# The gate's transposes read x1 instead of its shifted rows, and go first in the two drain steps

### Which function is being tuned?

```python
B, S, D, SC, NH, E = 64, 256, 256, 120, 16, 16
h = layernorm(x)                               # [64, 256, 256]
q = (h @ Wq.T + bq);  k, v = ctx @ Wk.T + bk, ctx @ Wv.T + bv
kv = einsum('bthd,bthe->bhde', k, v)           # 16 heads of 16
att = einsum('bqhd,bhde->bqhe', q, kv) / sqrt(16)
x1 = x + layernorm(att + h) * gamma + beta
h2 = layernorm(x1)
weights = softmax(h2 @ gate_w.T)               # 16 experts
top2_w, top2_idx = top_k(weights, 2)
y = relu(einsum('nh,edh->ned', h2, expert_w) + expert_b)
out = x1 + sum(y[top2_idx] * top2_w)
```

### What does the change do?

The transposes take x1 as their input and wait for x1. In the drain steps (64 and 65) they and the matmuls of zeros behind them stand before the ranks on TensorE, and the copy of the transpose is the first thing in ScalarE's step. VectorE waits for the transposes of two batches earlier before it overwrites an x1 buffer. The gate's weights are unchanged.

```diff
             def transpose_h2(b):
-                pe.wait_ge(s_h2, b.times(1, 1))
+                pe.wait_ge(s_x1, b.times(NT, NT))
                 if b.c >= 1:
                     pe.wait_ge(s_h2t, (b - 1).times(1, 1))
                 for c in range(KC):
                     for t in range(NT):
-                        mm = pe.transpose(ps_h2t[:, c, t, :], rows[:, b.buf(4), t, c * P:(c + 1) * P], ident[:])
+                        mm = pe.transpose(ps_h2t[:, c, t, :], x1[:, b.buf(2), t, c * P:(c + 1) * P], ident[:])
                 mm.then_inc(s_ph2t, 1)
...
                     project_q(s, 0)
+                if draining and (s - 2).exists():
+                    transpose_h2(s - 2)
+                    keep_warm(ps_kv, WARM_H2)
                 if (s - 3).exists():
                     rank_tokens(s - 3)
-                if (s - 2).exists():
+                if not draining and (s - 2).exists():
                     transpose_h2(s - 2)
-                    if draining:
-                        keep_warm(ps_kv, WARM_H2)
...
                 p, b, f, nxt = s - 1, s - 2, s - 3, s + 1
+                draining = s.c >= NB
+                if draining and b.exists():
+                    copy_h2_t(b)
                 if b.exists():
                     inverse_root(2, b)
...
-                if b.exists():
+                if not draining and b.exists():
                     copy_h2_t(b)
...
                 if b.c >= 2:
                     dve.wait_ge(s_h2, (b - 2).times(1, 1))
+                    dve.wait_ge(s_ph2t, (b - 2).times(1, 1))
```

### Where does the old version spend its time?

How to read it: one execution, slowest core, us unless ns; L and a number is a source line. 1 busy time by engine, 2 the same in 40 slices (tenths; PEclk the granted TensorE clock), 3 DMA queues, 4 the chain that set the end, 5 groups by cost and what they waited for, 6 DMA issues and landing times.

```text
span 831.4 us, 20806 instructions
## 1 busy us (share of the span) xinstructions
PE 743.6 (89%) x5453; PEld 654.7 (79%) x5458; DVE 671.1 (81%) x2291; ACT 587.0 (71%) x1683; POOL 578.8 (70%) x774
## 2 busy tenths in 40 slices
PE   8999999999999999999999987987885789998860
PEld 5887888888788888888885787987784689998750
DVE  5999999999999999999998788867873456765540
ACT  5997999998899999899984465645652456765530
POOL 6586677777677767766666377777776467777776
PEclk9999999999999999999999999989998999999995
DMA  7897799999999889433311799999985999999622
GB/s 227 169 254 227 208 278 279 298 296 287 286 302 296 273 270 279 122 103 97 96 59 60 237 310 323 313 318 313 313 290 211 267 389 404 405 398 330 206 102 101
DMA packets 132879, 207.76 MB, mean 250 GB/s; under 512 B 34975, under 2 KB 67231, under 8 KB 132791
## 3 DMA queue, kind: packets, MB, share of 16 engines
q1 hardware_dynamic: 103719, 123.43, 45.9%
q0 software_dynamic: 28784, 83.02, 32.6%
q10 hardware_dynamic: 288, 0.27, 0.1%
HBM read 93.14 MB, written 109.33 MB: 244 GB/s over the span
## 4 chain that ended last, share of the span: by engine, by line
PE 34%; DVE 24%; issue 13%; POOL 11%; DMA 11%; ACT 4%; SPq 3%; DVEq 0%; POOLq 0%; ACTq 0%
POOL out_rows L728 7%; PE ps_q L807 5%; DVE y L1287 4%; DMA we<-row_in 3%; DVE scaled L1274 3%; DVE st L1177 3%; DMA bins<-row_in,put_at 3%; DMA row_in<-bins 3%; PE ps_att L775 2%; PE ps_mg L829 2%; DVE att L1254 2%; DVE kv L1260 2%; PE ps_q L928 2%; PE ps_q L929 2%; PE ps_q L930 2%
## 5 line engine op out<-in xcount | busy, mean ns | idle before, releaser
L700 POOL DMA_INDIRECT bins<-rows x128 | 129.2, 1009 | 69.9 <-POOL rows L691 47.9
L728 POOL DMA_INDIRECT out_rows<-y,put_at x135 | 130.8, 969 | 57.3 <-issue 37.0
L728 POOL DMA_INDIRECT bins<-row_in,put_at x135 | 130.9, 970 | 53.5 <-issue 45.3
L807 PE MATMUL ps_q<-h_t,wq 128*128 128x256 f32 x512 | 131.9, 380 | 2.2 <-ACT h_t L1055 2.2
L807 PEld LDWEIGHTS ps_q<-h_t,wq 128*128 128x128 f32 x512 | 91.7, 189 | 16.3 <-ACT h_t L1055 3.9
L1177 DVE BATCH_NORM_STATS2 st<-y 128x6 f32<-128x512 f32 x128 | 89.6, 701 | 6.4 <-DMA y<-in_x 4.2
L928 PE MATMUL ps_q<-we_head,row_head 128*128 x288 | 87.9, 305 | 5.9 <-DVE row_rest L1467 5.9
L587 POOL TENSOR_TENSOR c_rest<-c_sb,c_head 128x240 fp32r<-128x240 f32 x64 | 47.6, 743 | 59.0 <-DVE y L1287 55.8
L675 POOL TENSOR_TENSOR y<-y,beta_sb 128x512 f32<-128x512 f32 x64 | 85.0, 1328 | 0.8 <-DVE y L1287 0.8
L1125 ACT ACTIVATE ps_q<-ps_q,row_in 128x256 f32<-128x256 f32 x128 | 51.9, 444 | 43.4 <-PE ps_q L930 42.8
L930 PE MATMUL ps_q<-we,row_head 128*128 x288 | 81.5, 283 | 0.0
(11 more groups left out here) (216 smaller groups left out, 2327.4 us busy)
## 6 DMA issues: line engine op xcount, KB each, us to landing
bins<-zeros SPq DMA_DIRECT2D x35, 1024.0 KB, 4.7
row_in<-bins SPq DMA_DIRECT2D x120, 260.0 KB
row_in<-bins SPq DMA_DIRECT2D x150, 132.0 KB, 2.0
y<-in_x SPq DMA_DIRECT2D x64, 256.0 KB
c_sb<-in_ctx_t SPq DMA_DIRECT2D x64, 120.0 KB, 2.7
we<-in_we_t SPq DMA_DIRECT2D x8, 512.0 KB, 5.2
we<-be_dram POOLq DMA_DIRECT2D x8, 512.0 KB, 8.8
we<-row_in POOLq DMA_DIRECT2D x8, 512.0 KB, 7.3
```

The costliest lines, as they stand in the source:

```text
L700: pool.indirect_dma_start(out=bins[0], in_=r[:, t, :], out_offset=bass.IndirectOffsetOnAxis(ap=r[:, t, POS_COL:POS_COL + 1].bitcast(I32), ...
L728: pool.indirect_dma_start(out=bins[1] if k == 0 else out, in_=row_in[:, t, :] if k == 0 else y[:, t, :], out_offset=bass.IndirectOffsetOnA ...
L807: mm = pe.matmul(ps_q[dc][:, 0:S], wq[:, c, dc * P:(dc + 1) * P], h_t[:, c, :, :], start=(c == 0), stop=(c == KC - 1))
```

### What were the times without the change?

| | |
|---|---|
| median of 3 runs | 834.35 us (833.31 to 835.29) |
| profiled execution | 833.14 us, span 831.4 us |
| granted TensorE clock, mean | 0.973 |
| PE busy | 743.6 us (89%) |
| DVE busy | 671.1 us (81%) |
| ACT busy | 587.0 us (71%) |
| POOL busy | 578.8 us (70%) |

### What did the forecast say?

VectorE was taken to set the pace, about 6.6 us a step; full steps and the extra wait counted nothing, and the drain's +1.0 us passed one for one to the expert stage, giving 835.3 us, range 833.0 to 837.5.

### Did it help?

About level: a run takes 0.27% more time than it did.

The changed kernel takes 836.88 us (median of 22 runs, 833.91 to 839.5); the kernel before takes 834.67 us in 22 runs measured beside it. The ratio is 1.0027 with a 95% interval of 1.0014 to 1.0039: 2.2 us slower, between 1.2 and 3.3.

What follows compares the result with a forecast made beforehand.

Steps and rivals of the forecast that it cites:

- a term that the sum had at nothing: Full steps, VectorE: one more wait per batch, on transposes some 8 us back, priced at nothing.
- the rival that priced it: Full steps: VectorE's extra wait costs 0.04 us in 62 batches, 2.5 us, for 837.8 us; slower by over 0.2% given 0.28.
- without idle time before it: Full steps, VectorE: the profile before showed x1 written with no idle time ahead, VectorE setting the pace.
- VectorE sets the pace at 6.6 us: While batches flow, VectorE was taken to set the pace, one step about every 6.6 us.
- The drain: Two drain steps: x1 of batch 63 2.2 us late, last scores read about 452.0 instead of 451.05; +1.0 us in sum.
- Nothing to gain in full steps: Full steps, TensorE: transposes take x1 but stay behind the same work, so nothing is gained.
- Faster if the warming matmuls did not hold the first copy back: Drain, batch 62: without that hold only the head start stays, about 1.5 us, for 832.9 us; faster by over 0.2% given 0.12.
- head start: Last drain step, batch 63: transposes directly follow x1, 2 us sooner, just repaying the delay; about 1.5 us if nothing delays it.

### Why was the prediction right, and which term was missing?

The prediction was 835.3 us, no clear change with a lean to slower, in a range from 833.0 to 837.5. The kernel took 836.88, 2.2 us slower where a loss of 1.0 was worked out. The range held it, but with some luck: the larger part of the loss came from a term that the sum had at nothing, and the rival that priced it, at 837.8, lay outside the range. Within 0.2% had been given 0.60 and slower than that 0.28; it was slower.

**The main cause is VectorE's extra wait, which was priced at nothing.** The kernel before with this wait alone took 1.0021 of its time (1.0011 to 1.0032), 1.8 us more. In its trace each of twelve steady steps is 0.03 us longer, (80.09 - 79.72) / 12. Over all full steps this comes to about 0.9 us (1.4 in the changed kernel), as only the short steps, 31 of 60, take up the 0.03 here. The reasoning was that transposes some 8 us back never hold VectorE up. They never did; the wait itself takes the time. It stands together with four others in front of x1, behind the first weights (of the two experts per token), an instruction of 0.16 us, and there VectorE's next start goes by them: x1 starts 0.08 us behind the first weights with two waits, 0.18 with four, 0.21 with five and 0.37 with eight. The waits go two to a wait instruction, and by the starts in the traces an instruction with one wait takes 0.07 us and one with two 0.10. The fifth wait turned one of the first kind into one of the second, which is the 0.03. Behind an instruction of 0.7 us the same waits cost nothing: with the extra wait moved there the twelve steps took 79.72 us, with four extra ones 79.66. The row that showed x1 "without idle time before it" showed only that no gap was open, not that the 0.18 us could be neither closed nor lengthened. The alternative of the prediction, a wait at 0.04 us in 62 batches, 2.5 us in all, had the right mechanism and a price somewhat high. Its premise that VectorE sets the pace at 6.6 us holds for about half of the steps: in the kernel before, every second step of the middle has VectorE wait 0.05 to 0.07 us for ScalarE.

The Trainium skill says on its page "Perfetto Trace Analysis", section "Identifying Dependency Chains", that an instruction which waits on several engines may have separate instructions for the additional wait conditions put before it. The trace agrees: between the first weights and x1 there are two such instructions in the kernel before, 21 and 50 ns long, two of 50 in the changed one, and one where only two waits stand. They are on VectorE's sequencer and are missing from the page and the timeline, so that there only the start of the next instruction gives them away. The Trainium skill's page "VectorE: DVE Perf Modes", section "Rules for kernel authors", advises for chained operations to "Minimize op *count*, not sems". For waits behind a short instruction this case disagrees: eight waits instead of four in one place cost 10 us (1.0106 to 1.0142).

**The drain (the steps behind the last batch) was sized at +1.0 us and measured +0.54 us at the last ranks, with its mechanism as predicted.** The last ranks are TensorE's matmuls that count batch 63 into the experts' bins. The prediction had the first copy of the transpose hold ScalarE until seven warming matmuls were through, x1 of batch 63 come late by that, and the last scores wait for batch 62's exponentials. With the drain's new order alone x1 of batch 63 came 1.9 us late (2.2 predicted) and the last ranks 0.54 us late; the time was 1.0008 (0.9998 to 1.0019). The first product of the expert stage came 0.8 us late, for a reason told under what stays open. The first copy does stand behind the seven warming matmuls, with ScalarE idle for 3.35 us ahead of it, and the exponentials of batch 62 do decide when the last scores are read. The exponentials of batch 62 came 2.4 us later, where the predicted start of 451.2 us is 2.8 behind the 448.43 of before (the prediction's text says 2.0 there, which does not fit its own times): ScalarE's logarithm starts 0.1 us before the copy ahead of it ends, in both steps, and the transposes started a little sooner than the chain of estimates had them. The last gate itself waited not for the copy, as predicted, but for the ranks of batch 62 ahead of it on TensorE; the scores were read later than it ended, so this cost nothing. Both terms together, 1.0021 and 1.0008, come to 1.0029, and 1.0027 was measured.

**Nothing to gain in full steps: right.** With the changed kernel's two waits replaced by one, and everything else of the change left in, the twelve steps took 79.74 us, against 79.72 before.

**"Faster if the warming matmuls did not hold the first copy back": the gain was missing.** The prediction had a head start of 1.5 us left in that case. No run takes these matmuls out, but one brings about what was supposed to follow. With the new order for batch 63 alone, x1 of that batch was on time, and yet the kernel took 0.9994 of its time (0.9979 to 1.0008), not 1.5 us less, which its interval leaves just possible but its last ranks, 0.3 us earlier, do not show. The last gate ended 1.4 us before its scores were read, since the copy, first in ScalarE's order, had put back the inverse root, the shift and the exponentials that VectorE needs before them. The head start is real, but it became a gain only when ScalarE took the inverse root first and the exponentials ahead of the shift: the last ranks came 1.6 us earlier, and with two warming matmuls instead of six and the copy ahead of the exponentials 2.2 us earlier, at 0.9976 of the time (0.9963 to 0.9990). At the first product of the expert stage these two are 1.4 and 1.5 us ahead of the kernel before.

**What stays open.** Two instructions of the table's making on VectorE took 0.44 and 0.35 us in the trace of the changed kernel, where they took 0.17 before; this puts another 0.26 us between the last ranks and the first product of the expert stage. All six traces with the new order and six warming matmuls ahead of the last transposes have it, and none of the five with the old order, so it comes with the new order. With two warming matmuls and the copy ahead of the exponentials it is 0.7 us, a third of what the ranks had gained. In the changed kernel the two instructions end at 457.94 and 457.97 us and a scatter of GpSimd's that runs beside them at 457.97, while before none runs beside them; that the scatter holds them up is not shown.

Nor do the steps explain the whole times. Step by step, up to batch 60, the extra wait alone is worth 0.9 us of the 1.8 measured, and the two waits fewer 3.1 of 4.2; the intervals of the times (0.9 to 2.7 and 2.5 to 4.9) just reach the first and hold the second, and kernels whose full steps are alike differ by 1.9 us over that stretch.

### What carries over to other kernels?

On the engine that sets the pace, a wait on a semaphore that has long passed is not free where it stands behind a short instruction: put waits behind the long ones, let one wait stand for two where one event follows the other, and count the wait instructions, which here carried two waits each. Moving two waits in this way was worth 0.9956 (0.9941 to 0.9970), more than the best reordering of the drain at 0.9976 (0.9963 to 0.9990), though the intervals touch. Look at the steps one by one before multiplying: a saving on one engine counts only in the steps that this engine paces.

In an in-order program, "first" is a place in a queue, not a time: before an item goes to the head, ask when its input arrives, and what the engine would have done until then. When the item that a stage waited for comes earlier, look at once for the next one in line, here the exponentials of the batch before.

### What did the runs show of the hardware?

- VectorE's instructions overlap: x1 starts 0.08 us behind the first weights, which take 0.16 us, when only two waits stand between them, and the bias starts 0.61 us behind an instruction of 0.70 us.
- Waits that have long passed cost 0.03 to 0.055 us each in front of x1, and nothing behind an instruction of 0.7 us, even four more in a row. They go two to an instruction of VectorE's sequencer; by the starts, one with a single wait takes 0.07 us and one with two 0.10.
- The page puts this cost down to nothing as long as it is small: with one extra wait the group's idle time rises from 1.3 to 3.1 us while its "issue" stays at 0.4, and only with four is nearly all of it (12.9 of 13.1 us) called "issue". The view of the wait's own line shows the instruction.
- Six warming matmuls or two in front of the last transposes gave the same mean granted clock, 0.971 and 0.972, and no dip before 493 us.
